# Memory layer: another order of products, projections and vector work in a tile, a prologue of its own, fewer relay transfers

### What does this kernel compute?

```python
xn = _ln(x, ln_in_g, ln_in_b)
k = xn @ Wk.T + 0.1 * _modifier(xn, km_w1, km_b1, km_w2, km_b2)   # gelu between w1 and w2
v = xn @ Wv.T + 0.1 * _modifier(xn, vm_w1, vm_b1, vm_w2, vm_b2)
q = xn @ Wq.T + 0.1 * _modifier(xn, qm_w1, qm_b1, qm_w2, qm_b2)
k, v, q = _ln per head of 64 (12 heads)
def step(M, kvq):
    k_t, v_t, q_t = kvq
    out_t = jnp.einsum('bhdk,bhk->bhd', M, q_t)
    kn = k_t / (jnp.linalg.norm(k_t, axis=-1, keepdims=True) + 1e-06)
    pred = jnp.einsum('bhdk,bhk->bhd', M, kn)
    coef = pred + lr[None, :, None] * (pred - v_t)
    return (M - jnp.einsum('bhd,bhk->bhdk', coef, kn), out_t)
M_final, outs = jax.lax.scan(step, M0, (k_s, v_s, q_s))
out = gate * (outs @ Wo.T)
```

### Which lines change?

The slots before the first core become a prologue written out on each engine, which makes two units of inputs first and takes keys and queries of two tiles ahead of values. In the loop, transposes of keys come behind the value projections, the query and key-norm work of a tile moves to the next slot (with third buffers in zc and sq), and VectorE's sums are split from the work that waits for their roots. GpSimd runs a substitution in one piece, and the keys of an odd slot come after it. A unit's transposes stay in their slot, its modifiers move to the next one, and two of three copies of its second part move from ScalarE to VectorE. The relay's DRAM blocks become 32 x 32 in place of 16 x 16: AB goes out with 4 transfers per tile in place of 8, U0 comes back with 4 in place of 8, while Ab and Ub take two transfers per tile in place of one, with 16 x 16 corners cut out of the larger blocks; the off-diagonal blocks of U0 come from a zeroed region. The diff is cut to its core.

```diff
-        zc = sb("zc", [P, 2, PW])
-        sq = sb("sq", [P, 2, PW])
+        zc = sb("zc", [P, 3, PW])
+        sq = sb("sq", [P, 3, PW])
...
-        SLOTS = range(-AHEAD - 1, TILES)
-        units_after = {-AHEAD - 1: 0, -AHEAD: 1, 1: 2, 3: 3, 9: 4, 11: 5}
...
+        x_units, m_units = {1: 2, 3: 3, 9: 4, 11: 5}, {2: 2, 4: 3, 10: 4, 12: 5}
+
+        BANK = {"k0": 0, "k1": 1, "v0": 0, "v1": 1, "t0": 0, "t1": 1, "q0": 0, "t2": 1, "t3": 0, "q1": 1, "wo": 0,
+                "x1": 1, "x0": 0, "m0": 1, "m1": 0, "m2": 1}
...
+            sp.dma_start(ut.rearrange("j a h r t -> (j a h r t)").rearrange("(p w) -> p w", p=P),
+                         U0[:, 0:2, :, :].rearrange("p j h t -> p (j h t)")).then_inc(s["z"], 16)
...
+                for a in range(4):
+                    sp.dma_start(at[j, a].rearrange("h r t -> r h t"), AB[rows(a), n % AHEAD, :, 0, :]).then_inc(s["ao"], 16)
+                sp.wait_ge(s["ao"], after((n + 1) * 64))
+                sp.wait_ge(s["sub"], after(n // 2 * SUB))
+                for b in range(2):
+                    o = slice(b * BLK, (b + 1) * BLK)
+                    sp.dma_start(Ab[48 * b:48 * b + 48, j, :, :],
+                                 at[j].rearrange("a h r t -> (a h) r t")[:, o, o]).then_inc(s["ai%d" % j], 16)
+
...
+                    for b in range(2):
+                        o = slice(b * BLK, (b + 1) * BLK)
+                        sp.dma_start(ut[j].rearrange("a h r t -> (a h) r t")[:, o, o],
+                                     Ub[48 * b:48 * b + 48, j, :, :]).then_inc(s["uo"], 16)
+                sp.wait_ge(s["uo"], after((p + 1) * 64))
+                sp.wait_ge(s["us"], after(max(2 * p - 2, 0)))
+                for j in range(2):
+                    for a in range(4):
+                        sp.dma_start(U0[rows(a), (2 * p + j) % 4, :, :],
+                                     ut[j, a].rearrange("h r t -> r h t")).then_inc(s["ui%d" % j], 16)
...
-                    for j in range(2):
-                        for b in range(NBLK):
-                            o, t = slice(b * BLK, (b + 1) * BLK), slice(b % 2 * BLK, (b % 2 + 1) * BLK)
-                            sp.dma_start(U0[o, (2 * p + j) % 4, :, t], ut[j, b].rearrange("h s t -> s h t")).then_inc(s["ui"], 16)
...
-                    for b in range(NBLK):
-                        o, t = slice(b * BLK, (b + 1) * BLK), slice(b % 2 * BLK, (b % 2 + 1) * BLK)
-                        sp.dma_start(at[n % 2, b].rearrange("h s t -> s h t"), AB[o, n % AHEAD, :, 0, t]).then_inc(s["ao"], 16)
...
-                        for j in range(2):
-                            sp.dma_start(Ab[:, j, :, :], at[j].rearrange("i h s t -> (i h) s t")).then_inc(s["ai"], 16)
...
+            for i in range(TILES):
+                n = i + AHEAD
                 if i % 2 == 0:
-                    keys(i + AHEAD)
-                    values(i + AHEAD - 1)
-                    values(i + AHEAD)
-                elif is_tile(i + 1):
-                    substitute((i + 1) // 2, range(SPLIT))
-                    keys(i + AHEAD)
-                    substitute((i + 1) // 2, range(SPLIT, BLK - 1))
+                    if is_tile(n):
+                        keys(n)
+                    if i and is_tile(n - 1):
+                        values(n - 1)
+                    if is_tile(n):
+                        values(n)
                 else:
-                    keys(i + AHEAD)
+                    if is_tile(i + 1):
+                        substitute((i + 1) // 2, range(BLK - 1))
+                    if is_tile(n):
+                        keys(n)
...
+            def copies(u):
+                dve.wait_ge(empty[1], after(fill["x1", u]))
+                v.tensor_copy(xk[0:64, u % 3, 1:3, :],
+                              xk[0:64, u % 3, 0:1, :].broadcast_to([64, 2, 4 * P])).then_inc(s["xc"], 1)
...
+            def unit_sums(n):
+                dve.wait_ge(s["zq"], after(n + 1))
+                reduced(UNIT, sq[:, 2, :], s["sn"])
...
+            for i in range(TILES):
+                n, g, quad = i + AHEAD, i + AHEAD - 1, i % 2
+                if is_tile(g):
+                    query_sums(g)
+                if i >= 2:
+                    dve.wait_ge(s["ks"], after(i - 1))
+                    dve.wait_ge(s["va"], after(2 * i + 2))
+                    v.tensor_tensor(by_side(vh[:, ring(i), :]), in_banks(pc[:, :, 0:HF]), by_side(vh[:, ring(i), :]),
+                                    ALU.add).then_inc(s["r"], 1)
+                dve.wait_ge(s["ui%d" % quad], after((i // 2 + 1) * 64))
+                v.transpose(flat(T0[:]), flat(U0[:, i % 4, :, :])).then_inc(s["t0"], 1)
+                if is_tile(g):
+                    unit_sums(g)
+                    queries(g)
+                    unit_keys(g)
+                if is_tile(n):
+                    key_sums(n)
+                dve.wait_ge(s["yy"], after(i + 1))
+                v.tensor_tensor(flat(U[:]), pd[:, 1, 0:H * TK], flat(U0[:, i % 4, :, :]), ALU.add).then_inc(s["us"], 1)
                 if is_tile(n):
                     keys(n)
...
+                    value_sums(n)
                     values(n)
...
+            def modifiers(u):
                 r = u % 3
...
+                pe.wait_ge(empty[0], after(fill["x0", u]))
+                pe.wait_ge(s["xc"], after(u + 1))
...
+            inputs(0)
+            inputs(1)
+            modifiers(0)
+            modifiers(1)
+            both("k", 0)
+            both("k", 1)
+            both("q", 0)
+            both("q", 1)
+            both("v", 0)
+            turns(0)
+            both("v", 1)
+            turns(1)
+            both("k", 2)
+            both("q", 2)
+            both("v", 2)
+            both("k", 3)
+            turns(2)
+            both("q", 3)
+            both("v", 3)
+
+            for i in range(TILES):
...
+                if is_tile(n):
+                    both("k", n)
+                pe.wait_ge(s["t0"], after(i + 1))
...
+                last.then_inc(s["vt"], 1)
+                if is_tile(n):
+                    project("v0", n)
+                pe.wait_ge(s["vts"], after(i + 1))
...
+                last.then_inc(s["yy"], 1)
+                if is_tile(n):
+                    project("v1", n)
+                if is_tile(g):
+                    turn("t0", g)
...
+                if is_tile(n):
+                    project("q0", n)
+                if is_tile(g):
+                    turn("t2", g)
...
+                last.then_inc(s["ot"], 1)
+                if is_tile(g):
+                    turn("t3", g)
+                if is_tile(n):
+                    project("q1", n)
+                if is_tile(g):
+                    decays(g)
...
+                              start=q == 0, stop=q == PAIRS - 1)
+                last.then_inc(full[0], 1)
+                if i in x_units:
+                    inputs(x_units[i])
+                if i in m_units:
...
+            def squares(n):
+                act.wait_ge(s["ka"], after(2 * n + 2))
+                act.wait_ge(s["sn"], after(n))
+                A(sq[:, 2, :], kb[:, ring(n), :], ACT.Square).then_inc(s["zq"], 1)
...
-                A(by_chunk(x0[:, r, :]), by_batch(pj[:, 0, :]), ACT.Identity, bias=lin[:, 1:2], scale=lin[:, 0:1]).then_inc(empty[0], 1)
                 act.wait_ge(full[1], after(fill["x1", u]))
+                A(by_chunk(xk[0:64, r, 0, :]), by_batch(pj[0:64, 1, :]), ACT.Identity, bias=lin[0:64, 3:4],
+                  scale=lin[0:64, 2:3]).then_inc(empty[1], 1)
+                act.wait_ge(full[0], after(fill["x0", u]))
+                A(by_chunk(x0[:, r, :]), by_batch(pj[:, 0, :]), ACT.Identity, bias=lin[:, 1:2],
+                  scale=lin[:, 0:1]).then_inc(empty[0], 1)
+
```

More of the change, by code:

```diff
@@ new lines, in _ @@
+            decays(0)
+            decays(1)
+            sp.wait_ge(s["z"], after(16))
+            inverses(0)
+            decays(2)
+            for i in range(TILES):
+                if i % 2 and is_tile(i + 1):
+                    inverses((i + 1) // 2)
+                if is_tile(i + AHEAD - 1):
+                    decays(i + AHEAD - 1)
+                sp.wait_ge(empty[0], after(fill["wo", i]))
+                for a in range(4):
+                    at_row = (4 * (i % 2) + a) * NTOK + i // 2 * TK
+                    sp.dma_start(y[at_row:at_row + TK, :], yb[rows(a), i % 2, :]).then_inc(s["ys%d" % (i % 2)], 16)
@@ new lines, in _ @@
+            inputs(0)
+            inputs(1)
+            copies(0)
+            copies(1)
+            key_sums(0)
+            keys(0)
+            key_sums(1)
+            keys(1)
+            query_sums(0)
+            queries(0)
+            query_sums(1)
+            unit_sums(0)
+            unit_keys(0)
+            value_sums(0)
+            values(0)
+            unit_sums(1)
+            unit_keys(1)
+            queries(1)
+            decays(0)
+            value_sums(1)
+            values(1)
@@ new lines, in _ @@
+            decays(1)
```

(225 more changed lines are left out.)

408 lines of the change are left out of this document (163 added, 245 removed).

### What did one profiled run look like?

How to read it: one execution, slowest core, us unless ns; L and a number is a source line. 1 busy time by engine, 2 the same in 40 slices (tenths; PEclk the granted TensorE clock), 3 DMA queues, 4 the chain that set the end, 5 groups by cost and what they waited for, 6 DMA issues and landing times. The chain is left out here.

```text
span 2096.7 us, 59062 instructions
## 1 busy us (share of the span) xinstructions
PE 1505.7 (72%) x24984; PEld 1134.6 (54%) x24985; DVE 807.1 (38%) x1599; ACT 593.7 (28%) x1323; POOL 561.9 (27%) x697
## 2 busy tenths in 40 slices
PE   0697999974089999026588887898788775645992
PEld 0463445443079999013356665565666574544992
DVE  0113555536023333325443444454434410742542
ACT  0121555420033333015344433344343311210110
POOL 6101000002700000742645344353454520022004
PEclk9998999955589999558799899899999866857996
DMA  6000000024211111200110111101101112401112
GB/s 201 11 0 15 1 1 1 1 86 198 100 46 51 50 51 45 73 18 2 17 22 16 17 17 21 22 14 19 22 16 22 19 21 68 172 28 57 40 39 72
DMA packets 147513, 88.50 MB, mean 42 GB/s; under 512 B 95671, under 2 KB 138489, under 8 KB 147065
## 3 DMA queue, kind: packets, MB, share of 16 engines
q1 hardware_dynamic: 126602, 60.76, 10.5%
q0 software_dynamic: 8320, 17.71, 2.8%
q10 hardware_dynamic: 12384, 6.94, 1.1%
HBM read 52.19 MB, written 33.14 MB: 41 GB/s over the span
## 5 line engine op out<-in xcount | busy, mean ns | idle before, releaser
L1723 PE MATMUL m_pj<-m_wa,m_x 128*128 128x384 f32 x288 | 132.8, 543 | 18.3 <-ACT m_kq L1871 13.7
L1066 ACT ACTIVATE e_hT<-e_pH,e_ws 128x128 f32<-128x128 f32 x330 | 91.0, 374 | 162.1 <-PE e_pH L1044 162.1
L438 DVE TENSOR_REDUCE top<-aS 128x1 f32<-128x384 f32 x192 | 98.2, 553 | 95.8 <-PE aS L510 95.7
L1638 DVE TENSOR_REDUCE m_sm<-m_sq 128x12 f32<-128x768 f32 x96 | 90.5, 942 | 103.0 <-ACT m_sq L1863 102.9
L1127 POOL DMA_INDIRECT cb_y<-ys,pos x48 | 47.2, 984 | 280.3 <-SPq L1134 266.0
L1724 PE MATMUL m_pj<-m_wb,m_xk 113*128 113x384 f32 x288 | 121.2, 502 | 0.0
L1028 PE MATMUL e_pY<-e_w,e_hT 128*128 x660 | 116.3, 327 | 0.0
L1581 POOL TENSOR_TENSOR m_kb<-m_kb,m_gb 128x768 f32<-128x768 f32 x24 | 43.5, 1812 | 270.5 <-DVE m_kb L1645 270.5
L1606 POOL TENSOR_TENSOR m_prod<-m_Ub,m_Ab 96x30 f32<-96x30 f32 (+4 forms) x180 | 72.4, 402 | 157.0 <-DMA m_Ab<-m_blocks 144.7
L1028 PEld LDWEIGHTS e_pY<-e_w,e_hT 128*128 128x128 f32 x660 | 106.0, 190 | 0.1
L510 PE MATMUL aS<-kT,qT 32*128 32x384 f32 x384 | 103.1, 557 | 3.6 <-DVE top L438 3.4
(11 more groups left out here) (316 smaller groups left out, 3395.5 us busy)
## 6 DMA issues: line engine op xcount, KB each, us to landing
xs<-zero SPq DMA_DIRECT2D x7, 1024.0 KB, 11.9
e_x<-xs SPq DMA_DIRECT2D x55, 128.0 KB, 2.0
f_w<-in_e1w SPq DMA_DIRECT2D x8, 768.0 KB, 13.9
ys<-e_y ACTq DMA_DIRECT2D x55, 96.0 KB, 1.6
e_w<-in_e0w SPq DMA_DIRECT2D x8, 579.0 KB, 12.3
e_w<-in_e0w SPq DMA_DIRECT2D x8, 576.0 KB, 12.7
f_x<-xs SPq DMA_DIRECT2D x31, 128.0 KB, 2.0
m_blocks<-m_AB SPq DMA_DIRECT2D x192, 12.0 KB, 1.6
```

The costliest lines, as they stand in the source:

```text
L438: v.tensor_reduce(top[:, n // NT, n % NT, j, DH0:DH0 + 1], S[:, u % 2, 0:NTOK], AX.X, ALU.max, negate=True).then_inc(s_mx, 1)
L1066: last = nc.scalar.activation(hT[:, s, m, :], pH[:, s, m // 3, (m % 3) * P:(m % 3 + 1) * P], ACT.Gelu, bias=ws[:, s, W0 - NM + m:W0 - NM + ...
L1638: return v.tensor_reduce(sm[:, i, 0, :], heads(src), AX.X, ALU.add)
L1723: mm(pj[:, f, 0:HF], a0, wa[:, m, f * HF:(f + 1) * HF], start=True, stop=False)
```

### How fast was the old version?

| | |
|---|---|
| median of 3 runs | 2097.62 us (2088.92 to 2098.5) |
| the profiled execution | 2098.46 us, span 2096.7 us |
| busy in the span: TensorE matmuls, VectorE, ScalarE, GpSimd | 1505.7, 807.1, 593.7, 561.9 us |
| mean granted TensorE clock | 0.853 of full |
| first and last copy of a tile's output (m_yb, x24) | begin at 1058.5 and 1766.8 us |
| GpSimd's key product, one of them (m_kb by m_gb, L1581) | 1812 ns |

### What was predicted before the run?

TensorE's fixed order, with bubbles in it, was taken to bound the memory stage. About 14 us from units, 36 from other loop idle time and 20 from the prologue made 70 off 2097.6: 2028 us, between 1992 and 2072.

### What happened to the run time?

Run time went down by 4.7%.

The changed kernel takes 1998.76 us in the median of 4 runs (1987.92 to 2011.59) against 2098.06 us for the kernel before (2088.92 to 2106.79): a ratio of 0.953, 95% interval 0.9454 to 0.9605. The profiled execution took 1992.7 us (before 2098.46), so the two traces differ by 105.8 us, and where those lie can be read off.

A forecast was written before the change was run, and what follows sets the result against it.

The forecast's parts named there:

- Idle time of TensorE in the loop: Main loop: half of 72 us of other idle time, 36 us, plus 14 us at four units, would go.
- How the wait goes: TensorE's 13.5 us wait for VectorE's transpose of U0: the change gives TensorE something to run behind it.
- The clock: TensorE between 1300 and 1540 us: granted clock of 0.93, with matmuls busy for 203.86 of 240 us.
- The relay: Decay product to last U0 load, about 41 us per pair: fewer transfers save about 7, substitution some 4, partly given back.
- The prologue: Stretch before the loop, TensorE busy 51 of its last 80 us: a denser order should return 20 of some 130.
- The units: Four units in the loop, modifiers waiting for ScalarE's copies: 4 x 3.7, about 14 us off.
- The last four tiles: End of the kernel, a plain chain: claimed to stay, with no gain.
- The other side: Small pieces lengthen the DRAM path, odd-slot keys hold ScalarE's square: 5 us lost in ten pairs, near 2114 us; slower 0.06.

### Why was the prediction right, and 29 us short?

The main cause: at the head of each tile TensorE waits for VectorE's transpose of U0 (the inverted blocks, which come back through DRAM), and the change takes that wait away, 43.4 us to 1.0 us in the full tiles. Two limits held the transpose, and both had to go: VectorE did the last tile's query and key work ahead of it, and the relay through DRAM delivered U0 late. With the gaps gone TensorE's clock came up as well, 0.92 to 0.99 of full in the mean of the loop, which goes with 31.7 us less busy time for the same some 15,170 products. The evidence is from both sides: with VectorE's query and key work put back ahead of the transpose, all else as changed, the wait was 53.8 us and the kernel took 2093.3 us; with the old relay put back it was 31.1 us and 2044.76 us; in the kernel before, the relay alone gave 2076.93 us, the transpose alone 2094.53 us, both together 2054.88 us. The last is about half of the gain; the other half comes with the rest of the change and was not divided further.

Point by point. The prediction was 2028 us, 1992 to 2072; measured are 1998.76 us, inside the range.

- Idle time of TensorE in the loop: half of 72 us and 14 us for the units, 50 us in all, were forecast to go. 53.3 went, mainly the wait for the transpose (42.4) and the units' copies (14.2). The size was right, and the two waits were the ones that the prediction named; but the half was taken without a reason, so that the closeness is in part luck.
- How the wait goes: the prediction said that the change gives TensorE something to run behind it. For the transpose this is not what happened: TensorE's work just ahead of this wait, the projections to keys of a later tile, is the same in both kernels. What moved is the transpose itself, ahead of VectorE's query and key work and with its loads earlier.
- The clock: this is the step that failed. The sum took the granted clock of 0.93 as a given and let only idle time shrink. In the traces busy time fell by 31.7 us for the same products, which is most of what was missed (105.8 us gained in the traces, 70 forecast). That the gaps lower the clock here is shown by the kernel with VectorE's query and key work put back, which has a gap of 2.66 us or more in 18 of 19 full tiles: filled with useless products, the clock went from 0.92 to 0.98 and the time from 2093.3 to 2062.5 us. By single gaps the traces show it only in part: in the kernel before, the 96 products behind the wait took 1.48 us, at a granted clock of 0.50, after four of the five gaps of over 4.5 us (1.12 us at 0.80 after the fifth), and in the changed kernel 0.99 us in every full tile (at 1.00 at 1465.75 us). The gap's length alone does not decide: with VectorE's work put back, after gaps of 2.66 us, they took 0.99 us in some tiles (at a clock of 1.00 at 1411.28 us) and 1.48 us in others (at 0.50 at 1277.41 us). What else decides was not shown.
- The relay: 7 us from fewer transfers and 4 us from an undivided substitution, less what the small pieces take back. From the decays to the end of the loads' issue it is 34.2 us in place of 39.8. The substitution itself runs 15 us in place of 18 (1440.6 to 1455.7, and 1395.4 to 1413.6), and the loads that the first tile waits for are four in place of sixteen. The cut corners and their two more stores cost: from the store of Ub to the first load 5.5 us in place of 2.3. The prediction saw these, but not that the relay and VectorE's order hold the same moment, so that neither alone gives its share.
- The prologue: 20 us were forecast, the first output came 15.6 us sooner. Not all of this need be the prologue's own: in the two kernels that kept the old prologue and brought the transpose forward it came at 1050.9 and 1047.8 us, against 1042.9 in the changed kernel. The 5 to 8 us between are no more than the spread among the traces with the new prologue (1038.2 to 1045.8 us), so its own share is not shown.
- The units: 14 us of waits went, as forecast. What they were worth in time is not shown: with the modifiers put back beside the transposes, but two of the three copies left on VectorE, only 4.0 us of waits came back, and the kernel took 2007.65 us, which can't be told from the changed kernel.
- The last four tiles: forecast to stay, they took 103 us in place of 109.
- The other side, a longer relay through small pieces and ScalarE held by an in-order square, did not come: with 214,472 packets in place of 147,513 in the whole program the transpose waited 3.3 us for its loads in the full tiles in place of 17.1, and no wait of ScalarE for GpSimd's keys shows there.

Open is what the rest of the change gives beside the two limits: with both removed in the kernel before, the loop was still some 51 us longer than the changed one's, half of it idle time and half busy time at a clock of 0.95 in place of 0.99. It had 12.6 us of waits of projections for copies of the turned keys, 9.7 us in the units and 7.8 us at the transpose, which the changed kernel has not or hardly has; no run removes these one by one, nor puts the prologue or the divided substitution back alone.

### What carries over to other kernels?

Look for the one instruction at the head of each round that the busiest engine waits for (here a transpose on VectorE), and list all that stands ahead of what it waits for, in that engine's own program: work for later rounds can go behind it. If two producers meet at that instruction, moving one shows little (7 us and 22 us here, 47 us together), so read in the trace what the wait turns into before the idea is dropped. And where the profile's granted clock is under full, a TensorE gap may cost more than its length: here the kernel was 31 us faster with its gaps filled with useless work than with the same gaps empty, at a clock of 0.98 in place of 0.92 in the loop.

### What did the runs show of the hardware?

Gaps of 2.66 to 3.83 us, one in 18 of 19 tiles of some 30 us, went with a mean granted clock of TensorE of 0.92 in the loop; filled with useless products, with gaps of at most 1.4 us left there, it was 0.98, and the kernel was 31 us faster. Not every gap slowed the products right behind it: they took 0.99 us in ten of the 19 tiles (at 1411.28 us with a granted clock of 1.00) and 1.24 to 1.48 us in the other nine (at 1277.41 us with 0.50). And useless products need not pay: in the kernel before, nine fillings of 2.4 us closed some gaps and left 2.8 to 4.9 us of three others, behind which the products still took 1.48 us; the clock of the loop was 0.94 in place of 0.92, and the kernel got 0.4% slower.
